# GpSimd selects the band of the middle key rows on the exponentials, two heads at a time

### What is the reference?

```python
idx = jnp.arange(Nx)                                   # Nx = 512
band = jnp.abs(idx[:, None] - idx[None, :]) <= WINDOW  # WINDOW = 128
attn = jnp.where(band[None, None], attn, -jnp.inf)
local_out = jnp.einsum('bhnm,bhmd->bhnd', jax.nn.softmax(attn, axis=-1), v)
# topk_out: the same over the 128 best keys; global_out: over the first 64 keys
out = (local_out + topk_out + global_out) / 3.0
```

### What does the change do?

For the key rows 1 and 2 the band product is left out of `p2` (one matmul over both edge tiles); rows 0 and 3 keep theirs. When the exponentials of two heads are there, GpSimd sets what lies outside the band to zero in both edge tiles, with one `affine_select` for each side over two neighbouring buffers. `pv` of these rows waits for the selects, and `pv` of every row but the last stands behind the fourth unit of the next row (of the last row's two units, the second), not behind the second. GpSimd's other work (gathers, copies, sums, biases, scatters) is laid out unit by unit between the selects; the bias of the query, key and value rows is cut into four tiles.

```diff
+def gather_units(g):
+    return (5, 8, 11, 14) if g == 1 else (2, 5, 8, 11) if g in GATHER_EARLY else (12, 15, 18, 20)
+def selected_rows(g):
+    return tuple(r for r in (1, 2))
...
-        PT = [sb(f"PT{n}", [P, L]) for n in range(PT_RING)]
+        PT_ALL = sb("PT", [P, PT_RING, L])
+        PT = [PT_ALL[:, n, :] for n in range(PT_RING)]
...
+            def select_band(g, u):
+                r, n = row_unit(u)
+                lo, _ = key_range(r)
+                slot = (g * UNITS + u - 1) % PT_RING
+                pool.wait_ge(S["exp_done"], g * UNITS + u + 1)
+                for q, step in ((r - 1, 1), (r + 1, -1)):
+                    if 0 <= q < T:
+                        edge = PT_ALL[:, slot:slot + PAIR_AT, (q - lo) * P:(q - lo + 1) * P]
+                        last = nc.gpsimd.affine_select(edge, edge, [[0, PAIR_AT], [step, P]], ALU.is_ge, 0.0,
+                                                       base=0, channel_multiplier=-step)
+                last.then_inc(S["band_done"], 1)
...
             for g in range(NG):
...
+                for u in range(UNITS):
+                    r, n = row_unit(u)
+                    if r in selected_rows(g) and n % PAIR_AT == PAIR_AT - 1:
+                        select_band(g, u)
+                    if u == GOT_AT.get(g, 4) and g + 2 < NG:
+                        gathered(g + 2)
+                    if u == NORM_AT + 3 and g:
+                        attended(g - 1)
...
+                    if g + 3 < NG and u in gather_units(g):
+                        i = gather_units(g).index(u)
+                        gather(g + 3, range(i, i + 1))
+                    late_scatter(g, u)
...
-                if r < T:
+                if r in selected_rows(g):
+                    lo, hi = key_range(r)
+                    last = mm(bank[:, 0:(hi - lo) * P], KZ[g % 3][n][:, r * P:(r + 1) * P], QT2[g % 2][:, lo * P:hi * P],
+                              start=True, stop=True)
+                elif r < T:
...
-                pe.wait_ge(S["exp_done"], u + count)
+                if r in selected_rows(g):
+                    pe.wait_ge(S["band_done"], selects_through(g, r))
+                else:
+                    pe.wait_ge(S["exp_done"], u + count)
...
-                    if n == 1 and r:
+                    if r and n == (1 if r == T + 1 else HG - 1):
                         pv(g, r - 1)
```

More of the change, by code:

```diff
@@ L202, with selects_through @@
 TABLE_STEPS = {(14, 11): 0, (14, 14): 1, (14, 17): 2}
-SCATTERS = {9: (0, 0, (11, 14, 17, 20)), 10: (0, 4, (11, 14, 17, 20)), 12: (1, 0, (12, 15, 18, 21)), 13: (1, 4, (11, 14, 17, 20)),
-            14: (2, 0, (11, 14, 17, 20)), 15: (2, 4, (1, 4, 7, 10))}
+SCATTERS = {9: ((0, 0, 3), (0, 1, 8)), 10: ((0, 2, 15), (0, 3, 18)), 11: ((0, 4, 3), (0, 5, 8)), 12: ((0, 6, 3), (0, 7, 8)),
[3 rows of a table added]
 SEL_GROUP, SEL_AT = 5, 7
-GATHER_AT, GATHER_EARLY = ((12, 15, 18, 20), (2, 5, 8, 11)), (1, 2, 6, 9, 10, 12)
+GATHER_EARLY = (0, 1, 2, 3, 4, 6, 7, 8, 10)
+GOT_AT = {0: 8}
+PAIR_AT = 2
+def gather_units(g):
+    return (5, 8, 11, 14) if g == 1 else (2, 5, 8, 11) if g in GATHER_EARLY else (12, 15, 18, 20)
+def selected_rows(g):
+    return tuple(r for r in (1, 2))
+def selects_through(g, r):
+    before = sum(len(selected_rows(a)) for a in range(g)) + sum(a <= r for a in selected_rows(g))
+    return HG // PAIR_AT * before
 def a_steps(n):
@@ L443, in build @@
             zero_ready act_zero0 act_zero1 act_zero2 heads_zero keys_in0 keys_in1 top_keys_in0 top_keys_in1 stack stack_hi value_hi stack_v kv_ready kv_stored got0 got1 got_k p1_done max_done
-            misc_full misc_free p2_done exp_done pv_done out_s att_done
+            misc_full misc_free p2_done exp_done band_done pv_done out_s att_done
             route x_sum
@@ L713, in key_rows, with qkv_bias @@
                 nc.gpsimd.tensor_copy(KV[:, :, :, 0:K_W].rearrange("p t h c -> p (t h) c"), kst).then_inc(S["kv_ready"], 1)
[L715 to L722, removed]
+            def qkv_bias(b, g, t):
+                x = QKV[:, b * T + t, :]
+                if t == 0:
+                    pool.wait_ge(S["misc_free"], free("qkv", b, T - 1) + 1)
+                    pool.wait_ge(S["att_done"], g)
+                    pool.wait_ge(GOT_IN[(g + 3) % 2], got_done(g + 3))
+                    pool.wait_ge(S["band_done"], selects_through(g, T - 1))
+                    link(nc.gpsimd.tensor_tensor(VG[64:128, b, :], VG[64:128, b, :], ROW[64:128, 3 * D:4 * D], ALU.add))
+                last = nc.gpsimd.tensor_tensor(x, x, ROW[:, D:4 * D], ALU.add)
+                if t == T - 1:
+                    last.then_inc(S["c_bias"], 1)
             def global_values(b):
@@ L732, in global_values, with gather @@
                 pool.wait_ge(S["stack_v"], b + 1)
[L734 to L741, removed]
+            def gather(g, heads_of=range(HG)):
+                for i in heads_of:
+                    if i == 0 and g % GROUPS == 0:
+                        pool.wait_ge(S["kv_stored"], 16 * (g // GROUPS + 1))
+                    if i == 0 and g >= 2:
+                        pool.wait_ge(S["got_k"], g - 1)
                     if g >= 3:
-                        pool.wait_ge(S["p2_done"], (g - 3) * UNITS + GATHER_AT[(g - 3) in GATHER_EARLY][i] + 1)
+                        pool.wait_ge(S["p2_done"], (g - 3) * UNITS + gather_units(g - 3)[i] + 1)
                     c = g * HG + i
@@ L781, in scatter, with late_scatter @@
                     bounds_check=w.slots - 1, oob_is_err=False).then_inc(R[w.tag]["scattered"], 16)
[L783 to L787, removed]
+            def late_scatter(g, u):
+                for a, n, at in SCATTERS.get(g, ()):
+                    if at == u:
                         pool.wait_ge(S["p2_done"], g * UNITS + u + 1)
-                        scatter(LATE, a, first + n)
+                        scatter(LATE, a, n)
+            def select_band(g, u):
[9 more added lines that the diff above has]
+                last.then_inc(S["band_done"], 1)
             def tile_out(w, n):
@@ L865, in _ @@
             for g in range(NG):
[L866 to L870, removed]
                 b = g // GROUPS
@@ L874, in _ @@
                         rstd("t", a)
[L875 to L894, removed]
+                for u in range(UNITS):
[6 more added lines that the diff above has]
+                        attended(g - 1)
+                    if g == SEL_GROUP and u == gather_units(g)[0]:
+                        pool.wait_ge(S["sel_done"], 2)
+                    if g + 3 < NG and u in gather_units(g):
+                        i = gather_units(g).index(u)
+                        gather(g + 3, range(i, i + 1))
+                    late_scatter(g, u)
+                    if g in BIAS_C and T * HG <= u < T * HG + T:
+                        qkv_bias(BIAS_C[g], g, u - T * HG)
+                    if g == 1 and u in (17, 19):
+                        with_bias((u - 17) // 2, 4).then_inc(S["t_xb"], 1)
+                    if u == 18 and g % GROUPS == 2 and b and b + 1 < B:
+                        with_bias(b + 1, 4).then_inc(S["t_xb"], 1)
+                    if u == 16 and g % GROUPS == 0 and b + 1 < B:
+                        stacks(b + 1)
+                    if u == 18 and g % GROUPS == 0 and b + 1 < B:
+                        key_rows(b + 1)
+                        pool.wait_ge(GOT_IN[(g + 3) % 2], got_done(g + 3))
+                        pool.wait_ge(S["band_done"], selects_through(g, T - 1))
+                        global_values(b + 1)
@@ L2128, in _ @@
                         p1(*divmod(v, UNITS_Q))
-                    if n == 1 and r:
+                    if r and n == (1 if r == T + 1 else HG - 1):
                         pv(g, r - 1)
-                    elif n == 1 and g:
+                    elif n == 1 and r == 0 and g:
                         pv(g - 1, T + 1)
```

### What did one profiled run look like?

The page is one execution under the profiler, slowest core; times in us unless marked ns, Lnnn a source line. Parts: engine busy times, 40 slices in busy tenths (PEclk is TensorE's granted clock), DMA queues, the critical chain, the costliest instruction groups (busy, mean ns, idle before and its releaser), DMA issues.

```text
span 537.7 us, 12118 instructions
## 1 busy us (share of the span) xinstructions
PE 479.8 (89%) x3754; PEld 293.6 (55%) x3754; DVE 379.7 (71%) x1442; ACT 350.3 (65%) x835; POOL 235.6 (44%) x312
## 2 busy tenths in 40 slices
PE   7999899886738799999899998989999999889996
PEld 3477677765514454444454554545554553668875
DVE  5877777445976569989998789788797891245326
ACT  7587565794501956676876778767666657666753
POOL 3411075454647353306437243786244315355550
PEclk9999999998978889999999999999999999999999
DMA  7899011547330020000020000211000101765506
GB/s 221 294 360 340 30 40 51 208 157 269 94 94 9 18 66 17 17 9 13 15 76 11 16 14 17 76 31 42 16 19 27 38 8 48 259 232 182 200 16 195
DMA packets 52094, 51.65 MB, mean 96 GB/s; under 512 B 11811, under 2 KB 43689, under 8 KB 52032
## 3 DMA queue, kind: packets, MB, share of 16 engines
q1 hardware_dynamic: 46976, 44.52, 25.5%
q0 software_dynamic: 5056, 6.37, 4.4%
HBM read 12.11 MB, written 22.63 MB: 65 GB/s over the span
## 4 chain that ended last, share of the span: by engine, by line
PE 58%; DVE 18%; issue 9%; ACT 6%; DMA 5%; SPq 3%; POOL 1%; DVEq 0%; ACTq 0%; POOLq 0%
PE BANK L1889 7%; PE BANK L2061 4%; PE BANK L1978 4%; PE BANK L1925 4%; PE BANK L1845 4%; PE BANK L1953 3%; PE BANK L1857 3%; PE BANK L1981 2%; PE BANK L1984 2%; DVE XN_c L1523 2%; PE BANK L2192 2%; PE BANK L1930 2%; PE BANK L1794 2%; PE BANK L1956 2%; PE BANK L1872 2%
## 5 line engine op out<-in xcount | busy, mean ns | idle before, releaser
L1166 ACT ACTIVATE PT<-BANK 128x256 f32<-128x256 f32 (+2 forms) x352 | 156.8, 492 | 81.7 <-PE BANK L1953 59.6
L746 POOL DMA_INDIRECT GOT<-kv_rows,CHOSEN x64 | 65.4, 1022 | 42.9 <-PE BANK L1953 22.1
L1523 DVE CUSTOM_DVE_ANT_0 XN_c<-BANK,BANDQ 128x384 f32<-128x384 f32 (+1 forms) x128 | 67.9, 530 | 6.7 <-PE BANK L1925 4.9
L1523 DVE CUSTOM_DVE_ANT_0 XN_a<-BANK,BANDQ 128x256 f32<-128x256 f32 (+1 forms) x128 | 56.7, 443 | 20.2 <-PE BANK L1925 18.6
L1528 DVE TENSOR_REDUCE QST<-BANK 128x4 f16<-128x512 f32 x64 | 44.3, 696 | 14.8 <-PE BANK L1930 14.1
L1978 PE MATMUL BANK<-PT,V 128*32 128x256 f32 (+1 forms) x512 | 48.4, 450 | 0.4 <-ACT PT L1166 0.3
L1889 PE MATMUL BANK<-XNT_ALL,W 128*128 128x512 f32 x96 | 45.3, 596 | 0.0
L798 POOL DMA_INDIRECT yt_late<-QKV,IDY_late x31 | 30.4, 981 | 27.7 <-DVE QKV L1388 20.5
L980 ACT ACTIVATE PT<-BANK 128x512 f32<-128x512 f32 x48 | 27.8, 598 | 19.4 <-PE BANK L1889 19.0
L766 POOL TENSOR_TENSOR SUM<-NRM 128x128 f32<-128x128 f32 x16 | 7.3, 459 | 73.9 <-DVE NRM L1544 73.7
L1948 PE MATMUL BANK<-BANDK,IDB 128*128 128x256 bf16 x128 | 35.1, 275 | 0.7 <-ACT PT L1166 0.6
(11 more groups left out here) (369 smaller groups left out, 1244.3 us busy)
## 6 DMA issues: line engine op xcount, KB each, us to landing
xs_late<-W SPq DMA_DIRECT2D x1, 6984.0 KB, 36.3
xs_early<-W SPq DMA_DIRECT2D x1, 4680.0 KB, 16.3
KZB<-W SPq DMA_DIRECT2D x16, 256.0 KB, 2.5
KZC<-W SPq DMA_DIRECT2D x15, 256.0 KB
kv_rows<-KV SPq DMA_DIRECT2D x4, 768.0 KB, 3.7
PT<-W SPq DMA_DIRECT2D x11, 256.0 KB, 2.4
QKV<-xs_late SPq DMA_DIRECT2D x31, 72.0 KB, 1.9
W<-w SPq DMA_DIRECT2D x2, 1024.0 KB, 8.1
```

What stands on the lines that cost most here:

```text
L746: nc.gpsimd.indirect_dma_start(GOT[g % 2][:, i, :], None, KV_ROWS[g // GROUPS][:, :], bass.IndirectOffsetOnAxis(ap=CHOSEN[:, c:c + 1], axi ...
L1166: nc.scalar.activation(PT[u % PT_RING][:, 0:w], P2_BANK[u % SCORE_RING][:, 0:w], ACT.Exp, scale=SCALE).then_inc(S["exp_done"], 1)
L1523: nc.vector.tensor_tensor_reduce(out=JUNK[v % 2][:, 0:n], in0=P1_BANK[v % SCORE_RING][:, 0:n], in1=BANDQ[:, off:off + n], scale=1.0, scala ...
```

### What were the times without the change?

| | before |
|---|---|
| median of 3 runs | 540.77 us (540.07 to 541.81) |
| profiled execution, its own time | 539.5 us |
| its span in the trace | 537.7 us |
| TensorE busy | 479.8 us (89%) |
| VectorE busy | 379.7 us (71%) |
| ScalarE busy | 350.3 us (65%) |
| GpSimd busy | 235.6 us (44%) |

### Faster or slower?

New time over old: 1.0115, so slower.

The changed kernel takes 547.2 us (median of 10 executions, 545.34 to 552.13), the kernel before beside it 541.35 us (539.75 to 543.52). The ratio is 1.0115, with a 95% interval of 1.0085 to 1.0145: slower by 1.15%, 6.2 us. A ratio here is estimated from all executions of both kernels, so it can differ a little from the quotient of the two medians. The profiled execution took 551.33 us (span 549.6 us), 4 us above the median, so sizes are taken from the medians and the trace is read for the mechanism.

The account below looks back on a forecast made before the run. The prediction took TensorE to set the pace in the attention stage: 540.8 us, less 6 us won back from the band products, plus 2.5 us for stalls, gave 537.3 us, range 531 to 547.

Parts of the forecast that it names:

- TensorE sets the pace, so 40 to 50% of the 14 us of its order comes back: Attention stage: 128 band products at 0.11 us take 14 us out of TensorE's order; 40 to 50%, 6 us, comes back.
- The 0.11 us of a band product: TensorE, attention stage: the score product behind a band product starts 0.11 us later, 0.9 us a group.
- VectorE's maxima as the limit: Middle key rows: maxima cost 0.62 us for a unit of scores, up to 2.5 us for four, and hold TensorE.
- The later value products give the selects 1.5 us of slack: Middle rows: value products moved two units later leave the last pair of selects about 1.5 us beyond its exponential.
- A select takes 0.4 to 0.6 us: GpSimd, 128 selects over 128x256 elements: 0.4 to 0.6 us each, estimated from a copy; about 4 us a group.
- The rival with 1 us a select: GpSimd falls behind in middle rows, TensorE stalls 1 us in 16 groups, near 551 us; slower by over 0.3%: chance 0.30.
- Stalls of 2 to 3 us in all: Groups with early gathers: two gathers of 1.02 us share the middle rows' 5 us with 4 us of selects.

### Why was the prediction wrong?

The change was forecast to win 3.5 us, to 537.3 us, and lost 6.2 us. Main cause: GpSimd's selects, put between ScalarE's exponentials and TensorE's value products, cost about 5 us: the changed kernel's ratio to the one before is 1.0115, and 1.0019 with the selects left out and nothing else put back. What should have paid for them was not there: leaving out the band products in the old order brought 1.8 us, not 6, and moving the value products two units later cost 3.0 us by itself (ratio 1.0055). Against the forecast these are three errors of one direction: 4.2 us too much given back, 3.0 us for the move that the sum did not hold, and 2.7 us too little for the selects, together 9.9 us, where the forecast missed by 9.7.

- *TensorE sets the pace, so 40 to 50% of the 14 us of its order comes back.* This step failed, and it is the largest error of the sum. The 0.11 us of a band product was read rightly, but busy 24.71 of 25 us is not the same as being the limit of these rows. With the products left out of the old order the kernel took 539.08 us against 540.38 us (ratio 0.9966): 1.8 us by the ratio, 13% of the 14 us. In the later order of the value products the removal brought 2.7 us (ratio 1.0019 without the products and 1.0069 with them, no selects in either), still under half of 6. What holds TensorE in the middle rows is ScalarE: in the group looked at, TensorE came from the first to the sixth of the eight units of the two rows no faster without the products (2.82 against 2.84 us). ScalarE had two copies (0.70 and 0.35 us) and five exponentials (2.06 us) there, nearly without a pause; the forecast named VectorE's maxima as the limit and gave ScalarE no place in the sum.
- *The later value products give the selects 1.5 us of slack.* They do: with the selects left out, the value products of a middle row start 1.5 us or more after the row's last exponential in 29 of 32 rows. But the sum had no price for the move. Alone it cost 0.55%: a row is four units, one for each head, and four in a block find three score banks, TensorE waits for an exponential before the fourth (0.29 us in nine groups in that trace), and the value products that used to fill this time come after it. This missing term is almost the size of the whole forecast gain.
- *A select takes 0.4 to 0.6 us.* Right: 0.41 us. The rival with 1 us a select, ending near 551 us, did not come about.
- *Stalls of 2 to 3 us in all.* Half of what was measured: the selects cost 5.2 us (0.96% of 541 us; 3 to 7 us by the intervals). The forecast had the place right, gathers that share the middle rows with the selects: the last pair of a row ended 0.83 us after the row's last exponential where GpSimd was free, and 1.4 to 2.9 us after it in the 21 of 32 rows where a gather or a scatter of about 1 us stood directly before the selects. The trace of the changed kernel shows 3.4 us of value products waiting for selects, 0.9 us of TensorE waiting for GpSimd's sum of the three attention outputs, and 1.6 us of waits for the last layer's first rows, of which 0.7 us also stood without selects. The forecast priced only the first of these three.
- *How this cost divides is not settled.* Cutting the selects to 0.19 us each left a ratio of 1.0088, so some of it, and by the middle values most, does not depend on their length (0.69% remains of 0.96%, give or take 0.42%). But with full selects on a spare buffer, which TensorE never waits for, the ratio was 1.0198, with a granted clock of 0.965 and not 0.980. Both the wait and the queue behind the selects can cost it; their shares were not separated. With the selects left out of the last three groups the ratio was 1.0128 (1.0083 to 1.0173), so the cost is not shown to sit at the end. In the profiled executions the changed kernel took 6.7 us longer than the kernel without selects between the first exponential of group 1 and the last of group 15: nothing in groups 1 to 3, 0.8 us in group 4 (the wait for the sum of the three outputs), 1.4 us in groups 5 to 12, 0.5 us in group 13, and 2.1 and 1.9 us in groups 14 and 15. The 2.1 us of group 14 fall together with 6.8 us at the lower clock, and this execution was 4 us above the median, so these shares hold for it alone.

The parts measured add up to the whole within their intervals: -1.8 us for the products, +3.0 for the move, +5.2 for the selects, and 0 to 0.8 us for GpSimd's new layout (0.14%, not clear of zero) make 6.4 to 7.2 us, against 6.2 us measured.

### What carries over to other kernels?

Before work is taken off an engine, leave it out and look at the rows where it was: here an engine 99% busy gave back 13% of the time taken out of its order, because its neighbour's queue of copies and exponentials was as full in most of the same rows. The place of the value products among the score products has a price of its own: they may be filling the time in which the score banks empty, and moving them to gain slack should be timed alone. A step inserted between two engines on a third one can cost more than the waits for it that a trace shows: here that engine's whole queue waited at the step, 27 us for exponentials in front of the selects, and the consumer waited for whatever stood before it.

### What did the hardware show beyond that?

A select over 128x256 elements takes 0.407 us and one over 128x8 takes 0.194 us (medians), so about 0.19 us is fixed and an element costs 0.86 ns ((407 - 194) / 248). The Trainium skill, in "GPSIMD Engine Reference", section 3.1, gives 1.03 cycles an element for a short body, at 1.2 GHz; worked out as an estimate, that is 0.86 ns. The traces of this select agree with that figure.

VectorE's work did not slow beside the selects: in the attention the maxima over 128x384 took 553 ns on average before and after. (The 0.535 us that the forecast used mixes them with shorter ones over 128x256.)

TensorE's granted clock stood at its lower level (1.2 GHz) for stretches within the stage in some traces and not in others. In the changed kernel's trace there are two, of 3.4 us from 336.3 and of 6.8 us from 442.2 us; TensorE was busy 3.30 of 5 us ahead of the first, with one idle stretch of 1.75 us, and 4.70 of the 5 us up to 440 ahead of the second, with no idle stretch over 0.2 us:

```profile
330.00:335.00 5.00, 3.30 (x33) 1.36 (x32) 4.65 (x20) 4.43 (x12) 4.16 (x9) 1.00 0.12 27
335.00:340.00 5.00, 4.32 (x25) 2.04 (x26) 4.08 (x17) 3.30 (x9) 3.45 (x7) 0.66 0.06 10
...
435.00:440.00 5.00, 4.70 (x43) 1.96 (x35) 4.86 (x17) 3.55 (x10) 1.92 (x3) 1.00 0.07 20
440.00:445.00 5.00, 4.12 (x72) 2.50 (x73) 4.62 (x20) 1.69 (x4) 3.06 (x7) 0.72 0.08 30
445.00:450.00 5.00, 5.00 (x30) 2.44 (x34) 4.72 (x18) 1.86 (x5) 2.82 (x6) 0.60 0.06 18
```

The kernel without selects has the first (3.4 us from 332.8 us) and not the second, although TensorE was busy only 3.77 of 5 us between 435 and 440 us. Group 14, which holds the second, took 18.6 us in the changed kernel's trace and 16.5 us without selects. The executions of one kernel differ in their clock: its mean over an execution ran from 0.970 to 0.989 in the ten of the changed kernel, whose times spread over 6.8 us. What makes it fall is not shown here.
